# Expert stage of a transformer layer: gathered rows eight deep, results four deep, second bias by a matmul

### What does this kernel compute?

```python
x = x + cross_attention(layernorm(x), ctx)        # 32 sequences of 256 tokens, dim 256
x = x + _L0_ffn_ref(layernorm(x), ...)            # the part that the change touches

def _L0_ffn_ref(x, gate_w, gate_b, w1, b1, w2, b2):
    D = 256
    H = 1024
    E = 64
    K = 3
    C = 128
    xf = x.reshape(-1, D)
    T = xf.shape[0]
    logits = xf @ gate_w + gate_b
    top_l, top_i = jax.lax.top_k(logits, K)
    gates = jax.nn.softmax(top_l, axis=-1)
    fe = top_i.reshape(-1)
    fg = gates.reshape(-1)
    tok = jnp.repeat(jnp.arange(T), K)
    oh = jax.nn.one_hot(fe, E, dtype=jnp.int32)
    pos = (jnp.cumsum(oh, axis=0) * oh).sum(-1) - 1
    valid = pos < C
    buf = jnp.zeros((E, C, D), x.dtype).at[fe, pos].set(xf[tok], mode='drop')
    h = jax.nn.gelu(jnp.einsum('ecd,edh->ech', buf, w1) + b1[:, None, :], approximate=False)
    y = jnp.einsum('ech,ehd->ecd', h, w2) + b2[:, None, :]
    rows = y[fe, jnp.minimum(pos, C - 1)] * (fg * valid.astype(x.dtype))[:, None]
    out = jnp.zeros_like(xf).at[tok].add(rows)
    return out.reshape(x.shape)
```

### Which lines change?

The gathered rows get eight buffers (four more tiles that the attention no longer needs), and a gather is issued seven experts ahead, right after a scatter. The groups of the loops become eight experts long. The results get four buffers. The loads of b2, broadcast to 128 partitions for each expert, go away, with GpSimd's scaled bias and its second copy of the index; the scatter takes the gather's index. In their place b2 stands once on chip as two halves (a rounded F32R part in partitions 0 to 63, the rest in 64 to 127); for each expert VectorE spreads one column of a 0/1 table to 128 columns (`pick`), and TensorE multiplies it with the table into the PSUM tile of the result, ahead of the eight matmuls with w2.

```diff
--- before.py
+++ after.py
@@ -60,6 +60,8 @@
 XG = D + E
 EPS = 1e-5
 RING = 4
+GX = 8
+YS = 4
 NJ = HID // P
 DMA = 16
 STACK_DMAS = len(Q_RUNS) + len(K_RUNS)
@@ -210,9 +212,11 @@
         b1T = sb("b1T", [P, NJ, E])
         w1r = [sb(f"w1r{r}", [P, NK, HID]) for r in range(RING)]
         w2r = [sb(f"w2r{r}", [P, NJ, D]) for r in range(RING)]
-        b2r = [sb(f"b2r{r}", [P, D]) for r in range(RING)]
-        idx = [sb(f"idx{r}", [P, 1], U32) for r in range(RING)]
-        idx_out = [sb(f"idx_out{p}", [P, 1], U32) for p in range(2)]
+        b2_raw = sb("b2_raw", [P, D])
+        b2_parts = sb("b2_parts", [P, D], F32R)
+        picks = sb("picks", [P, E], F32R)
+        pick = [sb(f"pick{p}", [P, P], F32R) for p in range(2)]
+        idx = [sb(f"idx{r}", [P, 1], U32) for r in range(GX)]
         b1c = [sb(f"b1c{p}", [P, NJ]) for p in range(2)]
         gcol = [sb(f"gcol{p}", [P, 1]) for p in range(2)]
 
@@ -225,14 +229,13 @@
         tab = tables[:, 0:2 * E].rearrange("p (a e) -> p a e", a=2)
         unfilled, slots = tables[:, 2 * E:3 * E], tables[:, 3 * E:4 * E]
 
-        gx = [rows_in[:].rearrange("p t d -> p (t d)")[:, 0:XG] for rows_in in xb + xr]
-        hT, gxT, b2g, y = [], [], [], []
+        gx = [rows_in[:].rearrange("p t d -> p (t d)")[:, 0:XG] for rows_in in xb + xr + [xn, att, x1]]
+        gx.append(av[:].rearrange("p g t -> p (g t)")[:, 0:XG])
+        hT, gxT = [], []
         for flat in prob_flat:
             hT.append(flat[:, 0:HID].rearrange("p (j t) -> p j t", j=NJ))
             gxT.append(flat[:, HID:HID + D].rearrange("p (c t) -> p c t", c=NK))
-            b2g.append(flat[:, HID + D:HID + 2 * D])
-            y.append(flat[:, HID + 2 * D:HID + 3 * D])
-
+        y = [prob_flat[i % 2][:, HID + (1 + i // 2) * D:HID + (2 + i // 2) * D] for i in range(YS)]
 
         sm_ps = [ps(f"sm_ps{i}", [P, NT, M]) for i in range(2)]
         st_ps = [ps(f"st_ps{i}", [P, NT, S]) for i in range(2)]
@@ -277,10 +280,11 @@
         ln1_s, xn_s, ln2_s, rx_s, rg_s = sem("ln1_s"), sem("xn_s"), sem("ln2_s"), sem("rx_s"), sem("rg_s")
         qp_s, kp_s, xrb_s, count_s = sem("qp_s"), sem("kp_s"), sem("xrb_s"), sem("count_s")
 
-        idx_d, idx_s, idx_out_s, gx_in = sem("idx_d"), sem("idx_s"), sem("idx_out_s"), sems("gx_in", RING)
+        idx_d, idx_s, gx_in = sem("idx_d"), sem("idx_s"), sems("gx_in", GX)
         w1_in, w2_in = sems("w1_in", RING), sems("w2_in", RING)
         gxT_p, gxT_s, b1c_s, gcol_s = sem("gxT_p"), sem("gxT_s"), sem("b1c_s"), sem("gcol_s")
-        h_p, h_s, y_p, b2g_s, y_s = sem("h_p"), sem("h_s"), sem("y_p"), sem("b2g_s"), sem("y_s")
+        h_p, h_s, y_p, y_s = sem("h_p"), sem("h_s"), sem("y_p"), sem("y_s")
+        b2_in, picks_s, pick_s = sem("b2_in"), sem("picks_s"), sem("pick_s")
         y_out = sem("y_out")
 
         pace = sem("pace")
@@ -320,6 +324,8 @@
             sp.dma_start(wp[:], proj_w.rearrange("(c p) n -> p c n", p=P)).then_inc(const_in, DMA)
             sp.dma_start(gw[:], gate_w.rearrange("(c p) n -> p c n", p=P)).then_inc(const_in, DMA)
             sp.dma_start(b1n, b1).then_inc(const_in, DMA)
+            for half in range(2):
+                sp.dma_start(b2_raw[half * E:(half + 1) * E, :], b2).then_inc(b2_in, DMA)
 
             def load_stack(b, hf, stack, dram, runs, stored):
 
@@ -418,10 +424,8 @@
 
                 if not isinstance(e, int) or e >= RING:
                     wait(sp, y_p, e - RING + 1)
-                    wait(sp, b2g_s, e - RING + 1)
                     settle(sp)
                 sp.dma_start(w2r[r][:], w2[e].rearrange("(j p) n -> p j n", p=P)).then_inc(w2_in[r], DMA)
-                sp.dma_start(b2r[r][:], b2[e].partition_broadcast(P)).then_inc(w2_in[r], DMA)
 
             def load_group(use, final=False):
 
@@ -657,7 +661,7 @@
 
             def expert_turn(use, r):
 
-                e, p = use * RING + r, r % 2
+                e, p = use * GX + r, r % 2
                 wait(pe, gx_in[r], use * DMA + DMA)
                 wait(pe, gxT_s, e - 1)
                 for c in range(NK):
@@ -666,41 +670,43 @@
 
             def expert_in(use, r):
 
-                e, p = use * RING + r, r % 2
+                e, p, w = use * GX + r, r % 2, r % RING
                 wait(pe, gxT_s, e + 1)
-                wait(pe, w1_in[r], use * DMA + DMA)
+                wait(pe, w1_in[w], use * (2 * DMA) + (1 + r // RING) * DMA)
                 wait(pe, h_s, (e - 1) * NJ)
                 for j in range(NJ):
                     for c in range(NK):
                         last = mm(h_ps[p][j // 4][:].rearrange("p a t -> p (a t)")[:, (j % 4) * CAP:(j % 4 + 1) * CAP],
-                                  w1r[r][:, c, j * P:(j + 1) * P], gxT[p][:, c, :], start=(c == 0), stop=(c == NK - 1))
+                                  w1r[w][:, c, j * P:(j + 1) * P], gxT[p][:, c, :], start=(c == 0), stop=(c == NK - 1))
                     if j % 4 == 3:
                         last.then_inc(h_p, 1)
 
             def expert_out(use, r):
 
-                e, p = use * RING + r, r % 2
+                e, p, w = use * GX + r, r % 2, r % RING
+                wait(pe, pick_s, e + 1)
+                wait(pe, y_s, e - 1)
+                mm(y_all[p], pick[p][:], b2_parts[:], start=True, stop=False)
                 wait(pe, h_s, e * NJ + NJ)
-                wait(pe, w2_in[r], use * (2 * DMA) + 2 * DMA)
-                wait(pe, y_s, e - 1)
+                wait(pe, w2_in[w], use * (2 * DMA) + (1 + r // RING) * DMA)
                 for j in range(NJ):
-                    last = mm(y_all[p], hT[p][:, j, :], w2r[r][:, j, :], start=(j == 0), stop=(j == NJ - 1))
+                    last = mm(y_all[p], hT[p][:, j, :], w2r[w][:, j, :], start=False, stop=(j == NJ - 1))
                 last.then_inc(y_p, 1)
 
             def group(use, first=False, final=False):
 
                 if first:
                     expert_turn(0, 0)
-                for r in range(RING):
+                for r in range(GX):
                     expert_in(use, r)
-                    if r < RING - 1:
+                    if r < GX - 1:
                         expert_turn(use, r + 1)
                     elif not final:
                         expert_turn(use + 1, 0)
                     if r > 0:
                         expert_out(use, r - 1)
                     elif not first:
-                        expert_out(use - 1, RING - 1)
+                        expert_out(use - 1, GX - 1)
 
 
             pe.wait_ge(prob_s, NB * NH)
@@ -711,11 +717,13 @@
             pe.wait_ge(av_s, NB * 2)
             pe.wait_ge(x2T_s, NB)
             pe.wait_ge(idx_d, 3)
+            pe.wait_ge(x1_s, NB)
+            pe.wait_ge(picks_s, 3)
             group(0, first=True)
-            with pe.Fori(1, E // RING - 1) as use:
+            with pe.Fori(1, E // GX - 1) as use:
                 group(use)
-            group(E // RING - 1, final=True)
-            expert_out(E // RING - 1, RING - 1)
+            group(E // GX - 1, final=True)
+            expert_out(E // GX - 1, GX - 1)
 
 
         @block.scalar
@@ -1025,6 +1033,11 @@
             v.tensor_copy(b1T[:].rearrange("p j e -> p (j e)"), st_ps[0][:].rearrange("p a t -> p (a t)")).then_inc(const_d, 1)
             dve.wait_ge(const_d, DVE_CONST + 2)
             ramp_up(iteration, 1, 2 * LOOP_FROM)
+            dve.wait_ge(b2_in, 2 * DMA)
+            v.tensor_copy(b2_parts[:], b2_raw[:]).then_inc(picks_s, 1)
+            v.tensor_tensor(picks[:], ident[:, 0:E], ident[:, E:2 * E], ALU.add).then_inc(picks_s, 1)
+            dve.wait_ge(picks_s, 2)
+            v.tensor_tensor(b2_parts[E:P, :], b2_raw[E:P, :], b2_parts[E:P, :], ALU.subtract).then_inc(picks_s, 1)
             steady(dve, iteration)
             ramp_down(iteration)
 
@@ -1043,50 +1056,52 @@
 
             def turn(use, r):
 
-                e, p = use * RING + r, r % 2
+                e, p = use * GX + r, r % 2
                 wait(dve, h_s, (e - 1) * NJ)
                 v.tensor_scalar(b1c[p][:], b1T[:, :, bass.ds(e, 1)].rearrange("p j o -> p (j o)"), 1.0, None,
                                 ALU.mult).then_inc(b1c_s, 1)
+                wait(dve, y_p, e - 1)
+                v.tensor_scalar(pick[p][:], picks[:, bass.ds(e, 1)].to_broadcast([P, P]), 1.0, None,
+                                ALU.mult).then_inc(pick_s, 1)
                 wait(dve, gxT_p, e + 1)
                 wait(dve, h_p, (e - 1) * 2)
                 v.tensor_copy(gxT[p].rearrange("p c t -> p (c t)"), gxT_all[p]).then_inc(gxT_s, 1)
 
             def gates(use, r):
 
-                e, p = use * RING + r, r % 2
+                e, p = use * GX + r, r % 2
                 wait(dve, gx_in[r], use * DMA + DMA)
                 wait(dve, y_s, e - 1)
-                wait(dve, b2g_s, e - 1)
                 v.tensor_scalar(gcol[p][:], gx[r][:, bass.ds(e + D, 1)], 1.0, None, ALU.mult).then_inc(gcol_s, 1)
 
             def result(use, r):
 
-                e, p = use * RING + r, r % 2
```

(67 more changed lines are left out.)

### Where does the old version spend its time?

How to read it: one execution, slowest core, us unless ns; L and a number is a source line. 1 busy time by engine, 2 the same in 40 slices (tenths; PEclk the granted TensorE clock), 3 DMA queues, 4 the chain that set the end, 5 groups by cost and what they waited for, 6 DMA issues and landing times. The chain is left out here.

```text
span 1372.2 us, 34774 instructions
## 1 busy us (share of the span) xinstructions
PE 1235.8 (90%) x10195; PEld 1023.6 (75%) x10195; DVE 753.6 (55%) x2355; ACT 667.6 (49%) x1636; POOL 714.3 (52%) x1201
## 2 busy tenths in 40 slices
PE   3789999999999999999999948889899998989997
PEld 2567777777777777777777637888888888888887
DVE  3468989898888888888988861111111111111111
ACT  3267666666666676766666613222222222322221
POOL 4246576666666666666666243343344334433333
PEclk9599999999999999999999978999999999999999
DMA  4546565656565656565655465989999999999983
GB/s 119 136 115 169 155 170 145 173 149 171 149 168 148 170 148 171 146 172 150 170 139 148 134 240 186 305 284 294 292 322 297 309 302 290 327 294 307 303 272 70
DMA packets 221918, 281.49 MB, mean 205 GB/s; under 512 B 17200, under 2 KB 190896, under 8 KB 221872
## 3 DMA queue, kind: packets, MB, share of 16 engines
q1 hardware_dynamic: 209584, 262.04, 62.9%
q0 software_dynamic: 12288, 18.88, 6.4%
HBM read 227.90 MB, written 52.43 MB: 204 GB/s over the span
## 5 line engine op out<-in xcount | busy, mean ns | idle before, releaser
L879 DVE TENSOR_REDUCE mx<-sm_ps 128x2 f32<-128x512 f32 x512 | 340.6, 683 | 65.4 <-PE sm_ps L462 63.6
L754 ACT ACTIVATE prob<-st_ps 128x512 f32<-128x512 f32 x512 | 292.9, 594 | 58.6 <-PE st_ps L472 56.5
L1241 POOL DMA_INDIRECT out<-prob,idx_out x64 | 102.9, 1607 | 269.3 <-DMA out<-prob,idx_out 189.8
L462 PE MATMUL sm_ps<-k_stack,q_stack 96*128 96x256 bf16 x1024 | 202.1, 280 | 29.3 <-DMA k_stack<-k_dram 27.1
L472 PE MATMUL st_ps<-q_stack,k_stack 98*128 98x256 bf16 x1024 | 197.7, 275 | 0.3 <-ACT prob L754 0.3
L826 ACT ACTIVATE prob<-st_ps,b1c 128x128 f32<-128x128 f32 x256 | 73.2, 369 | 189.8 <-PE st_ps L675 189.8
L826 ACT ACTIVATE prob<-sm_ps,b1c 128x128 f32<-128x128 f32 x256 | 73.1, 369 | 186.7 <-PE sm_ps L675 186.7
L462 PEld LDWEIGHTS sm_ps<-k_stack,q_stack 96*128 96x128 bf16 x1024 | 81.6, 99 | 81.8 <-issue 45.1
L485 PE MATMUL av_ps<-prob,v_ones 128*32 128x256 f32 x2048 | 138.6, 389 | 0.0
L675 PEld LDWEIGHTS sm_ps<-prob,w1r 128*128 128x128 f32 x1024 | 121.3, 195 | 2.5 <-DVE prob L1052 0.9
L687 PE MATMUL av_ps<-w2r,prob 128*128 128x256 f32 x512 | 122.4, 394 | 0.0
(11 more groups left out here) (157 smaller groups left out, 2309.0 us busy)
## 6 DMA issues: line engine op xcount, KB each, us to landing
w1r<-in_L_ffn_w SPq DMA_DIRECT2D x64, 1024.0 KB, 7.6
w2r<-in_L_ffn_w SPq DMA_DIRECT2D x64, 1024.0 KB, 5.6
q_dram<-q_parts SPq DMA_DIRECT2D x32, 384.0 KB, 2.8
k_dram<-k_parts SPq DMA_DIRECT2D x32, 384.0 KB, 3.2
q_stack<-q_dram SPq DMA_DIRECT2D x64, 192.0 KB, 3.5
k_stack<-k_dram SPq DMA_DIRECT2D x64, 192.0 KB, 3.2
rows_dram<-rows SPq DMA_DIRECT2D x32, 320.0 KB, 2.5
xb<-in_x SPq DMA_DIRECT2D x32, 256.0 KB, 3.6
```

The source lines that it names most:

```text
L462: last = mm(sm_ps[h % 2][:, t], q_stack[p][0:ROWS, h, t * P:(t + 1) * P], k_stack[p][0:ROWS, h, :], start=True, stop=True)
L754: nc.scalar.activation(prob[quad % 2][:, s % 4], st_ps[s % 2][:], ACT.Exp, scale=float(HD) ** -0.5).then_inc(prob_s, 1)
L879: v.tensor_reduce(mx[b1_.parity][:, :, s], sm_ps[s % 2][:], AX.X, ALU.max).then_inc(mx_s, 1)
L1241: g.indirect_dma_start(out_rows[:, :], bass.IndirectOffsetOnAxis(ap=idx_out[p][:], axis=0), y[p], None, compute_op=ALU.add).then_inc(y_out ...
```

### What were the times without the change?

| | |
|---|---|
| median of 3 runs | 1369.12 us (1367.89 to 1375.29) |
| the profiled execution's own time | 1373.93 us |
| its span | 1372.2 us |
| granted TensorE clock, mean | 0.965 |
| PE / PEld busy | 1235.8 us (90%) / 1023.6 us (75%) |
| DVE / ACT / POOL busy | 753.6 us (55%) / 667.6 us (49%) / 714.3 us (52%) |
| DMA moved | 281.49 MB |

### What happened to the run time?

Run time went up by 0.91%.

The changed kernel took 1383.7 us (median of 4 runs, 1383.28 to 1385.91) against 1371.88 us of the kernel before (4 runs, 1367.89 to 1375.29) on the same chip: a ratio of 1.0091, 95% interval 1.0055 to 1.0126. It is slower by about 0.9%, 12 us.

What follows compares the result with a forecast made beforehand. The expert stage was taken as TensorE's 7.25 us plus 0.96 us bubble and 0.13 us bias matmul: 8.34 us per expert, 517 us against 516.6. With about 4 us of late scatters and loads, 1374 us was expected, range 1356 to 1392.

Steps and rivals of the forecast that it cites:

- The step without stalls: Expert stage: TensorE's own pace is 7.25 us per expert against 8.33 us real, so about 67 us are stalls.
- The stalls go: Expert stage: the change takes the gather stalls away and lets results run four deep; scatters stay one at a time.
- The bubble: Between output and input matmuls TensorE drains, waits for pick, then the copy: input matmuls start 0.96 us later per expert.
- The bias matmul: TensorE, expert stage: adds about 0.13 us per expert, estimated from a quarter or half of a 0.45 us output matmul.
- The remainder: Expert stage: some late scatters and loads should remain, about 0.07 us per expert, 4 us.
- The forecast way to 1386 us: Expert stage: scatters keep 8.5 us pace and add to the bubble, 8.6 us per expert; slower had chance 0.39.
- The faster way: Expert stage: overlap between drain and pick makes it 8.05 us per expert, about 1352 us; faster had chance 0.23.

### Why the range held, and where the sum fell short

**The main cause.** The kernel became 0.9% slower because the new copy `pick`, which spreads one column of a 0/1 table for the bias matmul, was put into VectorE's order ahead of the copy of the turned rows, and waits for the output matmuls of two experts back. TensorE issues those output matmuls right ahead of this expert's input matmuls, so it had to drain (finish all it had begun) and stand idle for VectorE once per expert. The proof is a swap of these two VectorE operations with nothing else moved: 1318.17 us, a ratio to the kernel before of 0.9656 (0.9585 to 0.9728), where the change as made has 1.0091. The step per expert falls from 8.52 us inside the loops to 7.36 us. Over the 62 steps of the stage the bubble, as this idle time with the drain is called below, costs about 70 us (14 steps of 0.93 us and 48 of 1.18 us) and the bias matmul 7 us, and the stalls that the deeper buffers removed had cost 67 us: that leaves about 9.5 us more, as measured (526.07 - 516.57).

**The step without stalls (right).** The prediction took TensorE's own pace as 7.25 us per expert and the real one before as 8.33 us, so 67 us of stalls. With the swap the pace is 7.36 us and TensorE is busy 100 of 100 us in the middle of the stage, with a granted clock of 1.00. Only 45.4 of the 67 us were idle time, though: TensorE was busy 471.17 of the 516.57 us, and its waits for gathered rows between 850 and 1350 us sum to 45.2 us. The other 21.7 us lay in busy time, as matmuls behind a stall lose their overlap with the ones before and can run slower. Behind one such wait, of 2.46 us, the 16 output matmuls at 900.01 took 5.40 us, where those at 890.01 had taken 3.65 us; the mean granted clock was 0.66 from 900 to 905 us and 1.00 in the stretches before and behind it. From 900 to 1300 us the kernel before had a granted clock of 0.97 to 0.98, the changed and the swapped kernel 1.00. A stall cost more than its idle time.

**The stalls go (right).** The changed kernel's waits show no wait for gathered rows and no scatter that waited for another; before, 43 scatters between 850 and 1350 us did.

**Why one short copy stops TensorE.** VectorE works its list off in order. The Trainium skill says in "PSUM — Partial Sum Buffer", section "Engine vs sequencer instructions", that ScalarE's, VectorE's and GpSimd's queues are strict FIFO. The trace agrees: the copy at 844.37 had its data since about 840.6 and ran only behind pick. That is why a new operation is judged by what it waits for, and by what stands behind it, rather than by its own 0.23 us.

**The bubble (right outside the loops, too small inside).** The forecast was 0.96 us. Outside the loops the step is 8.29 us: 8.29 - 7.36 = 0.93 us. That the total is so close is partly luck, as its two parts missed in opposite ways. From the end of the output matmuls to the input matmuls the forecast had 0.79 us and the trace has 0.63 us (844.21 to 844.84), since VectorE started the copy 0.14 us after pick and not 0.27 us. The other part, overlap of neighbouring matmuls that is lost in the drain, was put at 0.17 us and comes out as 0.93 - 0.63 = 0.30 us. Inside the loops, which hold 48 of the 62 steps, the step is on average (1304.64 - 894.72) / 48 = 8.54 us, so the bubble is 1.18 us. This is the term that was mis-sized. The hand-overs had been read from the first experts (0.04 and 0.06 us), which stand outside the loops; inside, the way from output to input matmuls takes 0.88 us. With both loops written out the steps are 8.28 us throughout, and the kernel took 1370.82 us against 1383.13 us on the same chip, 12.3 us less.

**The bias matmul (right).** It was put at 0.13 us and cost 0.11 us.

**The remainder, and where the 10 us went.** About 4 us were kept for late scatters and loads; the changed kernel's waits show none. With them the forecast had 8.34 + 0.07 = 8.41 us per expert, about 521.4 us for the 62 steps, where 526.07 us were measured: the loops added about 10 us to the forecast, and the 4 us that did not come hid nearly half of it. The other 5 us of the difference between 1374 and 1383.7 us lie in the starting point. The forecast stands on the 1369.12 us of the kernel before (with about 0.4 us for the steps and 4 us for the rest), while its rows came from an execution that took 1373.93 us.

**The other ways, and how firm the forecast was.** The forecast way to 1386 us, a scatter pace of 8.5 us on top of the bubble, has a number near the measured one, but its mechanism is absent: no scatter waited for another, and one took 4.1 us to land. The faster way, an overlap of drain and pick that brings the step to 8.05 us, did not come either; the only overlap seen is that of pick and copy. The range of 1356 to 1392 us was wide, it held the first of these and nearly the second, and "slower by over 0.5%" had only 0.39 against 0.38 for "within 0.5%". The mechanism was foreseen; that it outweighed the gain was not firmly so.

**What carried the potential gain.** The deeper buffers without the bias matmul, with the bias loaded and scaled as before, gave nothing: 1.0129 (1.0049 to 1.021) of the kernel before. The scaled bias stood on GpSimd behind a scatter that waits, and VectorE's results waited 235 us for it. With the bias scaled one expert ahead it was still 1.0071 (1.0041 to 1.01), because a scatter then took 7.8 us to land and about 0.9 us more to the next, 8.62 us a step. With the bias taken from the chip and the copies swapped the scatters took 7.1 us to land and 7.76 us a step. That is still slower than TensorE's 7.36 us: the wait from a result to its scatter grew from 1.35 to 21.1 us, and the four result buffers were just deep enough for 64 experts. After the swap the stage is thus close to the limit of the scatters as well as at that of TensorE.

"DMA: Bandwidth & Descriptors" of the Trainium skill, section "Issuing engines are not separate DMA queues", has transfers of all issuing engines interleave on the same 16 DMA engines. The scatter's time is in keeping with it: 4.1 us in the changed kernel, where the DMA share is 0.90, and 7.1 us in the swapped one, where it is 1.0. The share alone does not set it, as the next paragraph shows.

**What stays open.** In the run with the bias scaled one expert ahead the DMA share was only 0.93 in the middle of the stage, lower than the 1.0 of the swapped kernel, and yet its scatters took longer (7.8 against 7.1 us). Its w1 loads, too, took 10.4 us to land against 7.3 us. Its w2 load waits for the scaled bias, and w2, b2 and w1 go out within 1.4 us of each other, at 1107.48, 1108.04 and 1108.87; in the swapped kernel w2 and w1 are issued 3.7 us apart. Whether this bunching or the 131 KB of the bias load makes the scatter slower was not taken apart. Nor were TensorE's and VectorE's loops written out one at a time, and no run gave the swapped kernel more result buffers or a shorter scatter.

### What carries over to other kernels?

When an operation is added to an engine with slack, write down which wait it brings and which operation of the critical engine depends on what stands behind it in the same queue; an idle engine at one tenth busy can cost the busy one 1 us per step (here 0.93 to 1.18 us). If the operation needs a late event, put it behind the one that the critical engine waits for. Hand-overs on the path are to be read from the trace inside the loop, where most of the work runs, and not from the first iterations outside it; and more buffers ahead of a serial chain of transfers only delay the moment at which its pace is felt.

### What did the runs show of the hardware that was not expected?

- The same sequence of hand-overs between TensorE and VectorE took 0.88 us in a loop with register values and 0.63 us with constants. It did not show while it was hidden under matmuls (7.25 us per step in the kernel before, 7.36 us in the swapped one, both in loops) and cost 12 us of 1383 us when it was on the path.
- A scatter of 128 rows of 1 KB landed in 4.1 us at a DMA share of 0.90 and in 7.1 us at 1.0. The share is not all that counts: with the bias loads and weight loads issued close together it was 7.7 to 7.8 us at 0.92 to 0.93.
- The 16 DMA engines moved 323 to 330 GB/s in this stage when TensorE did not stall, more than the mean of about 302 GB/s in the kernel before.
